# Gathers of rows further forward on GpSimd, the first low part of z on VectorE, gathered statistics ahead of the first output rows, gathered transposes tile by tile

**Profiler page.** How to read it: one execution, slowest core, us unless ns; L and a number is a source line. 1 busy time by engine, 2 the same in 40 slices (tenths; PEclk the granted TensorE clock), 3 DMA queues, 4 the chain that set the end, 5 groups by cost and what they waited for, 6 DMA issues and landing times.

```text
span 197.5 us, 5228 instructions
## 1 busy us (share of the span) xinstructions
PE 178.9 (91%) x2052; PEld 137.3 (70%) x2052; DVE 133.2 (67%) x354; ACT 104.3 (53%) x207; POOL 117.6 (60%) x152
## 2 busy tenths in 40 slices
PE   7879899989999999999997889989799999999870
PEld 5677565869577885778865678979577568676550
DVE  5777688398653956538565589597684667988860
ACT  4437696183762657626574456774864755222200
POOL 1021888998899658990049197777320227666771
PEclk9999999999999999999999999999969999999998
DMA  6999520073008500090110003023200303011011
GB/s 166 291 361 361 189 106 3 0 251 126 3 2 276 201 0 0 0 265 0 66 42 3 3 0 106 27 74 115 84 24 0 109 0 108 0 53 56 0 63 45
DMA packets 12113, 17.68 MB, mean 90 GB/s; under 512 B 1192, under 2 KB 9512, under 8 KB 12096
## 3 DMA queue, kind: packets, MB, share of 16 engines
q1 hardware_dynamic: 11200, 15.77, 24.4%
q0 software_dynamic: 608, 1.58, 2.6%
q10 hardware_dynamic: 288, 0.12, 0.2%
HBM read 11.17 MB, written 4.72 MB: 80 GB/s over the span
## 4 chain that ended last, share of the span: by engine, by line
PE 55%; DVE 20%; ACT 6%; POOL 6%; DMA 5%; issue 5%; SPq 1%; DVEq 0%; POOLq 0%; ACTq 0%
PE bank L368 11%; PE bank L370 10%; PE bank L369 9%; DVE at L1328 4%; PE bank L425 4%; PE bank L445 4%; PE bank L450 3%; DMA xs<-in_x 3%; PE bank L434 3%; PE bank L382 2%; PE bank L417 2%; DVE ctx_lo L1012 2%; DVE xnT_lo L1012 2%; DMA qf<-scratch_x,gidx 2%; DVE at L1144 1%
## 5 line engine op out<-in xcount | busy, mean ns | idle before, releaser
L785 ACT ACTIVATE kf<-bank 128x512 f32<-128x512 f32 x24 | 12.6, 601 | 9.2 <-PE bank L417 9.2
L791 ACT ACTIVATE qf<-bank,cols_sb 128x512 f32<-128x512 f32 x24 | 14.7, 687 | 5.0 <-PE bank L425 5.0
L1445 POOL TENSOR_TENSOR ews_lo<-ew_st,ews_hi 128x512 fp32r<-128x512 f32 x12 | 15.1, 1284 | 1.3 <-ACT ews_hi L802 0.8
L1328 DVE SCALAR_TENSOR_TENSOR at<-bank,oh,at 128x256 f32<-128x256 f32 x28 | 13.5, 484 | 2.6 <-PE bank L370 1.1
L1431 POOL TENSOR_SCALAR xn<-xs,nm_cur,rs_cur 128x256 f32<-128x256 f32 x8 | 5.3, 677 | 15.4 <-PE bank L382 15.4
L368 PE MATMUL bank<-ews_hi,kT_hi 128*128 128x512 f32 x32 | 13.9, 433 | 0.2 <-DVE kT_lo L1012 0.2
L370 PE MATMUL bank<-ews_lo,kT_hi 128*128 128x512 f32 x32 | 13.1, 410 | 0.0
L369 PE MATMUL bank<-ews_hi,kT_lo 128*128 128x512 f32 x32 | 13.1, 410 | 0.0
L774 ACT ACTIVATE ctx_hi<-at 128x512 fp32r<-128x512 f32 x8 | 4.6, 623 | 15.0 <-DVE at L1144 15.0
L1519 POOL TENSOR_TENSOR ctx_lo<-kTf,ctx_hi 128x512 fp32r<-128x512 f32 x4 | 5.2, 1294 | 11.2 <-ACT ctx_hi L896 11.1
L368 PE MATMUL bank<-wo_hi,ctx_hi 128*128 128x256 f32 x32 | 9.4, 294 | 1.6 <-DVE ctx_lo L1012 1.6
(11 more groups left out here) (243 smaller groups left out, 610.2 us busy)
## 6 DMA issues: line engine op xcount, KB each, us to landing
ew_st<-in_ew SPq DMA_DIRECT2D x4, 768.0 KB, 4.7
scratch_x<-xs SPq DMA_DIRECT2D x4, 512.0 KB, 4.2
out<-kf SPq DMA_DIRECT2D x4, 512.0 KB, 3.0
ctx_sb<-in_ctx_t SPq DMA_DIRECT2D x3, 512.0 KB, 6.5
xs<-in_x SPq DMA_DIRECT2D x1, 1536.0 KB, 12.2
x_cur<-xs SPq DMA_DIRECT2D x3, 512.0 KB, 6.8
ctx_sb<-in_ctx_t SPq DMA_DIRECT2D x2, 256.0 KB, 4.7
xs<-in_x SPq DMA_DIRECT2D x1, 512.0 KB, 6.7
```

The lines of the kernel that those rows point to most:

```text
L785: act.activation(kf_flat[:, j * 512:j * 512 + 512], bank[2 + g][:], ACT.Relu).then_inc(kf_act, 1)
L791: act.activation(qf[:, j, :], bank[2 + g][:], ACT.Relu, bias=col(C_BF)).then_inc(qf_act, 1)
L1328: last = dve.scalar_tensor_tensor(acc, halves(bank[j])[:, r, :], oh[:, t, u:u + 1], addend, ALU.mult, ALU.add)
L1445: pool.tensor_tensor(ew2[1][:, b * ECB + n, :], ew_st[:, n, :], ew2[0][:, b * ECB + n, :].bitcast(F32), ALU.subtract).then_inc(ew_lo, 1)
```

**Timings so far.**

| | us |
|---|---|
| median of 3 runs | 197.41 |
| lowest to highest | 197.38 to 198.17 |
| the profiled execution's own time | 199.38 |
| its span in the trace | 197.5 |
| PE busy | 178.9 (91%) |
| DVE busy | 133.2 (67%) |
| POOL busy | 117.6 (60%) |
| ACT busy | 104.3 (53%) |

**Reference program.**

```python
x = x + tanh(g_xattn) * linear_attention(layernorm(x), ctx, ctx)          # 4 x 512 rows of 256
...
def _forward(x, index_b, index_t, ...):                                    # x is layernorm of the rows above
    sh = _ln(silu(x @ sw1.T + sb1) * (x @ sw2.T + sb2), s_ln_g, s_ln_b)    # every row
    shared_out = sh @ sw3.T + sb3
    x_moe = x[index_b, index_t]                                            # 512 gathered rows
    shared_scores = sigmoid(x_moe @ sg_w.T + sg_b)
    expert_scores = sigmoid(x_moe @ eg_w.T + eg_b)
    top1_idx = argmax(expert_scores + exp_bias, axis=-1)
    ...
    z = _ln(silu(h1) * h2, sel_ln_g, sel_ln_b)                             # hidden rows of the experts
    out_all = einsum('meh,edh->med', z, ew3) + eb3
    ...
    return shared_out.at[index_b, index_t].set(shared_moe_out + expert_moe_out)
x = x + tanh(g_ffn) * _forward(layernorm(x), ...)
```

**Modification.** GpSimd issues the gathers in two pairs, each back to back, with `rs3_pow(1)` between the pairs; before, `z_low(0)` and `rs3_pow(1)` stood between the first gather and the other three. The subtraction of `z_low(0)` is done by VectorE, after the statistics of batch 1. The fourth gather has a semaphore of its own, and VectorE takes the statistics of the first three gathered tiles once those are in, then the fourth's; all of this now stands ahead of the first batch's output rows (`shared_out(0, 2)`). ScalarE signals each normalised tile, and TensorE transposes tile by tile (both halves of a tile, then the next tile) after 2 fillers in place of 10.

```diff
+        xg_last = sem("xg_last")
...
             z_t(2)
-            keep_busy(10)
-
-            pe.wait_ge(xgn_ready, 1)
-            for k in range(KD):
-                transposes(xgn, bank[k], k, pe_xgt)
+            keep_busy(2)
+            for t in range(MT):
+                pe.wait_ge(xgn_ready, t + 1)
+                for k in range(KD):
+                    last = pe.transpose(bank[k][:, t * P:(t + 1) * P], xgn[:, t, k * P:(k + 1) * P], ident_sb[:])
+                    if t == MT - 1:
+                        last.then_inc(pe_xgt, 1)
             keep_busy(6)
...
                 for t in range(MT):
-                    last = act.activation(xgn[:, t, :], xg[:, t, :], ACT.Identity, bias=nrg[:, t:t + 1], scale=rsg[:, t:t + 1])
-                last.then_inc(xgn_ready, 1)
+                    act.activation(xgn[:, t, :], xg[:, t, :], ACT.Identity, bias=nrg[:, t:t + 1], scale=rsg[:, t:t + 1])\
+                       .then_inc(xgn_ready, 1)
...
             swiglu_stats(1)
+            dve.wait_ge(z_hi, 1)
+            low(zT2[0][1], z_full[0], zT2[0][0], zT_ready)
             swiglu(2)
             swiglu_stats(2)
             rows_lo(NB + 3)
-            shared_out(0, 2)
 
             step[0] = 0
-            dve.wait_ge(xg_in, 16 * MT)
+            dve.wait_ge(xg_in, 16 * (MT - 1))
             for t in range(MT):
+                if t == MT - 1:
+                    dve.wait_ge(xg_last, 16)
                 last = dve.bn_stats(stg[:, t, :], xg[:, t, :])
             link(dve_g, last)
             for t in range(MT):
                 last = dve.bn_aggr(mvg[:, t, :], stg[:, t, :])
             link(dve_g, last)
+            shared_out(0, 2)
             swiglu(3)
...
                 pool.indirect_dma_start(xg[:, t, :], None, scratch_x1, bass.IndirectOffsetOnAxis(ap=gidx[:, t:t + 1], axis=0))\
-                    .then_inc(xg_in, 16)
+                    .then_inc(xg_last if t == MT - 1 else xg_in, 16)
...
             gather_x1(0)
-            z_low(0)
+            gather_x1(1)
             rs3_pow(1)
-            for t in range(1, MT):
-                gather_x1(t)
+            gather_x1(2)
+            gather_x1(3)
             rs3_pow(2)
             z_low(1)
```

**Outcome.** The edit saved 1.3% of the run time.

| | before | after |
|---|---|---|
| median, us | 197.88 (10 runs) | 195.87 (10 runs) |
| lowest to highest, us | 197.38 to 199.66 | 194.99 to 196.95 |
| the profiled execution's own time, us | 199.38 | 195.19 |
| its span, us | 197.5 | 193.3 |
| its mean granted clock | 0.987 | 0.996 |

The ratio after to before is 0.9872, with a 95% interval of 0.9843 to 0.9902: 1.9 to 3.1 us less, 2.0 by the medians. The predicted 195.4 us lies 0.5 us under the median, as much as the kernel before went up from 197.41 (3 runs) to 197.88 (10 runs).

What follows compares the result with a forecast made beforehand. Bound by the chain of waits through last gather, VectorE's statistics, GpSimd's scale, ScalarE's normalising and transposes. Copies starting near 139.2 rather than 141.14 gave -1.9 us, so 195.4 us, in 193.6 to 196.4.

Steps and rivals of the forecast that it cites:

- the predicted sum: First gather to transposed copies: copies start near 139.2 rather than 141.14, in all -1.9 us.
- Issue of the last gather: GpSimd's list: z's low part, 1.30 us, leaves it, so the last gather is issued about 1.4 us earlier, near 130.0.
- Arrival: Last gather's landing: with 3.15 us from issue to arrival, its rows are in at about 133.1.
- Statistics of three tiles ahead of the last arrival: VectorE: about 1.06 of 1.42 us of statistics taken before; arrival to ScalarE's start 2.7 us instead of 3.78.
- ScalarE held by its last sigmoid: ScalarE: scale there near 135.9, sigmoid ends at 136.24; normalising starts then, 2.08 us earlier.
- Transposes without a wait, TensorE's own list setting the copies: TensorE, free at about 138.1, finds three tiles waiting; eight transposes take 1.09 us, copies start near 139.2.
- I expect that stretch again: Products behind the copies: granted clock 0.51 from 145 to 148 us stays, as the narrow gate products are unchanged.
- were it gone: Without the low clock from 145 to 148 us, about 1.5 us more would be won, giving 193.9.
- The way to end slower: Eight fillers less: low clock from the transposes through first experts' products, about 3 us more, 198.5; slower given 0.05.

**Why the prediction was right.**

The main cause is the shorter serial path through the gathered rows: from the first gather's issue to the copies of the transposed rows the traces show 17.10 us before and 14.94 after, 2.16 us less. The median fell by 2.0 us, from 197.88 to 195.87, and the predicted sum was 1.9. Nor is it the clock: among executions whose mean granted clock was above 0.990, the kernel before took 197.5 us and the changed one 195.6, again 1.9 less, though not timed side by side. Behind the copies, the five traces without a low clock there need 54.8 to 55.0 us whatever was changed ahead, so what the copies win reaches the end.

- **Issue of the last gather, predicted 1.4 us earlier: right, for an incomplete reason.** It is 1.45 us earlier (7.33 to 5.88 us behind the first). The prediction counted the 1.30 us of z's low part that leave GpSimd's list. Moving that part alone brought the last gather forward by 0.16 us and the time not at all (ratio 0.9985): GpSimd then waited 0.87 us for the statistics of batch 1. It is the second gather, put ahead of that wait, that turns the freed time into an earlier issue; with both alone the last gather was issued 1.45 us earlier, the path was 0.95 us shorter and the time 1.0 us less (ratio 0.9950, 0.9913 to 0.9986), of which part may be the clock, since above a mean clock of 0.990 it was 0.3 us.
- **Arrival, predicted 1.4 us earlier: the mis-sized term.** It measured 0.85 us (10.50 to 9.65). The prediction carried the old last gather's landing of 3.15 us over; in the profile after it was 3.74. That was not chance: in all eight traces (the two kernels and six between them) the gather issued 5.9 to 6.1 us behind the first took 3.4 to 4.1 us to land, the others 2.7 to 3.2. In the kernel before that was the third gather, with 3.6 us in the very trace the prediction was made from, and the new last gather stands at its place; why it lands later is not shown. Over all traces the last gather of the new order is there 9.3 to 10.1 us behind the first one's issue, that of the old order, with z's low part among the gathers, 10.1 to 10.5.
- **Statistics of three tiles ahead of the last arrival, predicted 1.06 us: right.** From arrival to normalising it is 2.80 us in place of 3.78, so 0.98. With this order alone put back it was 3.77 again, the path 1.41 us longer and the time 2.4 us higher, the rest of which goes with the low clock that 11 of its 12 executions showed; with the gathers put back instead it was 3.78 from the third tile on, which then came only 0.3 us ahead of the fourth, too late to be taken early.
- **ScalarE held by its last sigmoid: nearly.** The prediction had the sigmoid end after the scale was there, and so set the normalising's start. The sigmoid ended at 135.59 us and the scale came 0.36 us later, so the scale set the start, 1.83 us earlier than before against the 2.08 predicted (both counted from the first gather's issue). The 0.25 us cost nothing, because in the prediction it was not ScalarE but TensorE that set the copies.
- **Transposes without a wait, TensorE's own list setting the copies: right, and this is why the sum held.** The prediction had TensorE free 14.06 us behind the first gather's issue and the copies 1.09 us later. TensorE went from its two fillers straight into the eight transposes, at 13.98 us, and the copies started 0.96 us later; the fourth normalised tile came just in time for the last two transposes. So from normalising to copies it is 2.49 us, 0.33 less than before, where the prediction had 2.96, and the late arrival was made up. There was no slack left: in this trace a later landing would have moved the copies. With the old transposes and ten fillers put back it was 3.32 and the time 0.3 us higher by the medians, within the spread of the runs.
- **"I expect that stretch again", of the low clock from 145 to 148 us: wrong for most executions after the change, right in its price.** The profiled execution of before had it, and its 199.38 us lie 1.5 above the median of 197.88, which was a hint; the profile after did not have it. Traces with it need 56.4 to 56.5 us from the copies to the end, traces without it 54.8 to 55.0, so 1.5 us, as predicted. But the 1.9 us were taken off about 197.41, the median of the first three runs, and executions of the kernel before without the stretch take 197.5: so that median does not seem to hold it, and the 193.9 predicted for "were it gone" took off what did not stand there. A mean granted clock of 0.990 or less showed in 28 of 52 executions before and in 2 of 10 after. So the difference of the two spans, 4.2 us, holds 2.16 us of path, 1.5 of clock and 0.5 from ahead of the change.
- **The way to end slower, fillers taken out and a longer low clock: did not come.** With eight fillers less the clock held in the profiled execution. Nor do fillers keep it up: ten more in the kernel before, with TensorE's gap closed, changed neither the time (ratio 1.0003) nor, as far as can be told, the share of low-clock executions (7 of 12).

What stays open is whether the change itself makes the low clock rarer. 2 of 10 against 28 of 52 suggests it, and with the statistics put back 11 of 12 executions were low; but no run isolates what sets it off, and it is not needed for the gain: the path alone accounts for the medians' 2.0 us, and the executions above 0.990 show 1.9 us by themselves. If it is rarer, that may be part of what takes the ratio, 1.9 to 3.1 us, above the path.

**What to carry to other kernels.**

Time freed in an in-order engine's list is worth something only if the next instruction can use it; look for the wait behind it, and fill that wait with the transfer that others need. Where a stage waits for several transfers, take what has landed before the last one comes, but only if the earlier ones come early enough: the early statistics took 0.98 us off the path with the gathers in pairs, and about 0.3 without. When a transfer is moved in a list, price its landing from the one that stood at the new place, not from its own. Before subtracting one span from another, set each profiled execution's own time beside its median and compare the stretches between marks that both traces share.

**What the runs showed of the hardware that had not been expected.**

The granted clock fell to 0.50 (1.2 GHz) with TensorE almost fully occupied ahead: in the kernel with 20 fillers it was busy from 137 to 141 us without a break, for 1.92 of the next 2 us and for 0.82 of the one from 143 to 144, and then ran at 0.50 from 145 to 148. What it did last before the fall were 16 narrow products of 9 columns (1.95 us), then products of 512; the same products stood there in the profile after, where the clock held. What sets the fall off is not shown. The kernel before fell in some executions and not in others: its profiled one did, and 24 of 52 had a mean of 0.994 or more, too high to hold 3 us at half the clock, which alone takes about 0.007 off (an estimate, 3 x 0.49 / 197.5). The Trainium skill ("TensorE: Matmul & The Clock Gate", section "Part 1: The HAM clock gate") says of the clock's rise at a kernel's start that it comes at another product from one execution of the same kernel to the next; these executions show the like for a fall in the middle of a kernel.

Gathers of one tile of 128 rows, each 1 KB, took GpSimd 0.95 to 1.11 us apiece to issue, and 2.7 to 4.1 us to land. The long landings were not spread at random: in each of the eight traces one gather, the one issued 5.9 to 6.1 us behind the first, took 3.4 to 4.1 us and the other three 2.7 to 3.2, in both orders. The Trainium skill ("DMA: Bandwidth & Descriptors", section "Anatomy of one DMA — SWDGE (gpsimd) path") gives a fit of about 2.0 us plus bytes over 436 GB/s per transfer, 2.3 us for 128 KB as an estimate; the traces show more, and a spread that the fit has not.
